# Two interleaved batch streams: another table of run lengths for the order of their steps

## The diff under test

The table of run lengths is replaced. The streams, the steps in each stream, their waits, tiles and shapes are the same; 314 and 315 groups are taken in another interleaving, and banks, slots and semaphore counts follow from it. The diff shows both tables whole.

```diff
--- before.py
+++ after.py
@@ -222,15 +222,15 @@
 
 
 TURNS = [
-    2, 1, 1, 1, 1, 2, 3, 2, 8, 2, 1, 3, 2, 1, 9, 1, 3, 1, 21, 1, 3, 1, 8, 1, 5, 3, 3, 1, 3, 1, 3, 1, 7, 1, 2, 2,
-    3, 1, 3, 1, 2, 2, 4, 1, 5, 1, 2, 3, 1, 1, 3, 1, 1, 1, 1, 1, 1, 3, 4, 1, 2, 2, 1, 1, 1, 1, 1, 1, 1, 2, 5, 3,
-    1, 1, 2, 3, 2, 1, 1, 6, 2, 1, 2, 2, 1, 2, 1, 7, 1, 1, 3, 2, 1, 2, 1, 2, 1, 8, 1, 6, 2, 5, 1, 2, 1, 1, 1, 4,
-    1, 1, 2, 1, 1, 1, 2, 5, 2, 1, 1, 4, 3, 5, 1, 1, 1, 1, 3, 1, 1, 2, 1, 4, 2, 2, 1, 3, 1, 2, 1, 1, 1, 1, 1, 3,
-    3, 2, 1, 2, 2, 4, 1, 1, 1, 5, 1, 1, 2, 2, 1, 2, 1, 4, 1, 1, 3, 5, 2, 1, 2, 1, 1, 1, 2, 1, 2, 1, 1, 1, 2, 2,
-    1, 1, 1, 1, 3, 1, 1, 4, 2, 4, 2, 3, 2, 2, 3, 2, 2, 1, 1, 1, 2, 2, 1, 2, 5, 8, 3, 2, 1, 1, 1, 1, 1, 2, 2, 2,
-    1, 2, 1, 2, 1, 2, 4, 1, 2, 5, 1, 1, 3, 2, 1, 3, 1, 2, 2, 3, 1, 2, 3, 4, 3, 1, 1, 2, 2, 1, 1, 1, 1, 1, 1, 3,
-    1, 1, 1, 1, 6, 2, 1, 1, 2, 5, 2, 1, 3, 2, 1, 1, 1, 4, 2, 2, 1, 2, 1, 2, 1, 4, 1, 1, 1, 2, 2, 1, 3, 1, 1, 1,
-    1, 1, 1, 2, 2, 2, 1, 1, 2, 3, 1, 1, 1, 1, 1, 1, 3, 1, 1, 4]
+    1, 1, 4, 1, 3, 3, 2, 2, 4, 1, 2, 3, 7, 1, 2, 1, 5, 1, 4, 1, 11, 4, 1, 3, 2, 1, 1, 1, 1, 2, 2, 1, 1, 1, 1, 1,
+    3, 2, 3, 1, 1, 1, 4, 1, 1, 2, 2, 3, 1, 2, 2, 2, 3, 1, 2, 1, 5, 4, 2, 1, 1, 1, 10, 1, 1, 1, 2, 1, 3, 2, 1, 2,
+    1, 2, 2, 3, 2, 1, 1, 1, 1, 2, 1, 1, 1, 6, 1, 1, 1, 1, 2, 3, 3, 1, 1, 1, 1, 1, 6, 1, 1, 1, 2, 2, 1, 3, 2, 2,
+    1, 6, 1, 2, 3, 2, 1, 4, 1, 1, 1, 1, 1, 1, 1, 1, 2, 1, 2, 1, 1, 1, 1, 2, 4, 2, 1, 1, 1, 1, 1, 1, 2, 1, 1, 1,
+    1, 3, 3, 1, 4, 2, 2, 2, 3, 1, 2, 1, 1, 4, 2, 1, 3, 1, 2, 1, 1, 1, 3, 2, 1, 2, 2, 1, 2, 1, 2, 2, 1, 1, 10,
+    10, 2, 5, 1, 1, 1, 2, 1, 5, 2, 8, 1, 1, 2, 1, 1, 2, 1, 1, 1, 1, 2, 1, 1, 1, 3, 1, 1, 2, 2, 4, 3, 3, 4, 3, 2,
+    2, 4, 3, 1, 2, 3, 2, 2, 5, 5, 3, 1, 6, 2, 3, 4, 2, 1, 1, 2, 1, 1, 1, 1, 1, 1, 1, 1, 3, 1, 2, 1, 2, 1, 1, 1,
+    4, 1, 4, 1, 4, 1, 3, 1, 1, 1, 1, 1, 2, 3, 3, 1, 1, 1, 1, 5, 2, 2, 3, 3, 1, 1, 1, 1, 1, 1, 1, 1, 1, 1, 1, 1,
+    5, 1, 2, 2, 3, 2, 1, 2, 3, 1, 1, 1, 1, 3, 3, 2, 1, 2, 4, 1, 1, 1, 1, 2, 2, 1, 2, 1, 8]
 
 
 def whole_order():
```

## The computation

```python
x = x + L0_xattn(_layernorm(x), ctx, ctx, mask, ...)   # 16 heads, 77 context keys, masked softmax
x = x + L0_ffn(_layernorm(x), ...)       # self-attention over 512 tokens, then argmax of 8 experts:
#   x = x + softmax(q @ k.T / sqrt(8)) @ v @ wo + bo
#   idx = argmax(hn2 @ gate_w + gate_b); moe = (relu(hn2 @ w1[idx] + b1[idx]) @ w2[idx] + b2[idx])
x = x + L1_xattn(_layernorm(x), ctx, ...)              # 77 context keys, ALiBi bias
x = x + L1_ffn(_layernorm(x), ...)       # top 256 of 512 tokens by router score get
#   sigmoid(score) * (gelu(h @ W1 + b1) @ W2 + b2) added
```

## Where the time went without the edit

| | |
|---|---|
| median of 3 runs | 802.9 us |
| profiled execution, its own time | 804.56 us |
| span of the profile | 802.8 us |
| mean granted clock of TensorE | 0.956 |
| TensorE busy | 693.4 us (86%) |
| VectorE busy | 390.3 us (49%) |
| ScalarE busy | 298.0 us (37%) |
| GpSimd busy | 73.3 us (9%) |
| instructions | 12214 |

### Profiler output for the unedited kernel

How to read it: one execution, slowest core, us unless ns; L and a number is a source line. 1 busy time by engine, 2 the same in 40 slices (tenths; PEclk the granted TensorE clock), 3 DMA queues, 4 the chain that set the end, 5 groups by cost and what they waited for, 6 DMA issues and landing times.

```text
span 802.8 us, 12214 instructions
## 1 busy us (share of the span) xinstructions
PE 693.4 (86%) x4696; PEld 367.4 (46%) x4696; DVE 390.3 (49%) x909; ACT 298.0 (37%) x353; POOL 73.3 (9%) x78
## 2 busy tenths in 40 slices
PE   0887999987999999599798589899999799998965
PEld 0633332334763333489444433333333378984434
DVE  1625843646326422570614865786643442135067
ACT  0231354541334346232135233535656522212533
POOL 5105400110001000100100100100000110000010
PEclk9995999999999999599989799999999989999998
DMA  6400000003200000140000000000000032200000
GB/s 185 168 0 1 1 1 1 1 1 101 67 2 0 1 1 1 37 131 15 1 1 1 27 1 1 1 1 1 1 1 2 0 118 78 83 1 1 2 0 27
DMA packets 16223, 21.34 MB, mean 27 GB/s; under 512 B 3971, under 2 KB 9027, under 8 KB 15912
## 3 DMA queue, kind: packets, MB, share of 16 engines
q1 hardware_dynamic: 15304, 18.92, 7.7%
q10 hardware_dynamic: 864, 1.64, 0.6%
HBM read 19.50 MB, written 1.05 MB: 26 GB/s over the span
## 4 chain that ended last, share of the span: by engine, by line
PE 72%; DVE 16%; ACT 5%; issue 3%; SPq 2%; POOL 1%; DMA 1%; POOLq 0%; DVEq 0%
PE pair L852 11%; PE pair L862 7%; PE pair L840 6%; PE pair L913 6%; PE pair L713 5%; PE pair L925 5%; PE pair L820 5%; PE pair L766 3%; DVE nm L1088 3%; PE pair L808 3%; PE pair L799 3%; ACT probs L684 3%; DVE negmax L1039 2%; PE pair L791 2%; PE pair L934 2%
## 5 line engine op out<-in xcount | busy, mean ns | idle before, releaser
L1088 DVE TENSOR_REDUCE nm<-pair 128x2 f32<-128x1024 f32 x128 | 153.4, 1223 | 131.2 <-PE pair L840 130.7
L684 ACT ACTIVATE probs<-pair 128x1024 f32<-128x1024 f32 x128 | 127.0, 1024 | 95.3 <-PE pair L840 51.6
L840 PE MATMUL pair<-k,q 32*128 32x512 f32 x512 | 125.3, 646 | 5.7 <-ACT k L660 2.6
L852 PE MATMUL pair<-q,k 32*128 32x512 f32 x512 | 120.8, 635 | 4.7 <-ACT probs L684 3.5
L615 POOL TENSOR_TENSOR rstd<-vareps,small 128x4 f32<-128x4 f32 x24 | 24.8, 1033 | 677.1 <-DVE vareps L1021 677.1
L668 ACT ACTIVATE probs<-pair 103x1024 f32<-103x1024 f32 x48 | 46.5, 1020 | 64.8 <-PE pair L808 64.7
L862 PE MATMUL pair<-probs,vx 128*32 128x512 f32 x512 | 67.8, 604 | 0.5 <-ACT probs L684 0.5
L852 PEld LDWEIGHTS pair<-q,k 32*128 32x128 f32 x512 | 36.3, 184 | 64.5 <-issue 32.3
L1039 DVE TENSOR_REDUCE negmax<-pair 128x8 f32<-128x616 f32 x64 | 47.4, 793 | 33.8 <-PE pair L791 33.1
L913 PE MATMUL pair<-zT,w 128*128 (+1 forms) x352 | 61.1, 301 | 0.0
L913 PEld LDWEIGHTS pair<-zT,w 128*128 128x128 f32 x352 | 53.5, 192 | 2.7 <-issue 0.7
(11 more groups left out here) (170 smaller groups left out, 876.1 us busy)
## 6 DMA issues: line engine op xcount, KB each, us to landing
w<-in_w SPq DMA_DIRECT2D x44, 256.0 KB, 2.8
w<-in_w SPq DMA_DIRECT2D x2, 1024.0 KB
xa<-in_x SPq DMA_DIRECT2D x4, 256.0 KB, 3.2
out_dram<-xc SPq DMA_DIRECT2D x4, 256.0 KB, 2.4
w_sb<-in_w ACTq DMA_DIRECT2D x2, 320.0 KB, 6.4
mask_in<-in_mask SPq DMA_DIRECT2D x4, 154.0 KB, 3.9
wqk<-in_wqk ACTq DMA_DIRECT2D x1, 512.0 KB, 7.6
fw<-in_fw SPq DMA_DIRECT2D x2, 256.0 KB
```

What stands on the lines that cost most here:

```text
L684: ins = nc.scalar.activation(dst, src, ACT.Exp)
L840: ins = nc.tensor.matmul(one(q, k), v.q1[rows, g, qt * P:(qt + 1) * P], v.k1[rows, g, :], start=True, stop=True)
L852: ins = nc.tensor.matmul(one(q, k), v.k1[rows, g, kt * P:(kt + 1) * P], v.q1[rows, g, :], start=True, stop=True)
L1088: ins = nc.vector.tensor_reduce(heads[:, 2 * cp:2 * cp + 2, DK:DK + 1], two(q)[:], AX.X, ALU.max, negate=True)
```

## A guess before measuring

TensorE was taken to set the time, busy 693.4 of 802.8 us, leaving about 109 us idle to win or lose. The sum was 802.9 - 3 - 8 + 4 = about 796 us, range 780 to 816 us.

## Timing with the edit

Run time went down by 4.8%.

With the new table the kernel takes 764.54 us (median of 4 runs, 763.61 to 765.32) against 802.9 us before: ratio 0.952, with a 95% interval of 0.9504 to 0.9537, or 38.4 us less. The profiled execution has a span of 762.1 us at a mean granted clock of 0.972 (before: 802.8 us at 0.956). The prediction's range of 780 to 816 us did not hold it.

A forecast was written before the change was run, and what follows sets the result against it.

The forecast's parts named there:

- Direction and mechanism: Whole kernel: the order changes only TensorE's idle time and the clock after it; faster, chance 0.53.
- The start: Before 22 us: the first stream's mask, key projection, transposes and query projection run in TensorE's idle time; 3 us won.
- The middle: Two 20 us stretches with both streams in thin stages: a third of 18.2 us idle plus slow clock, about 8 us won.
- Which stages meet: Second stream some 20 groups further at the first's self-attention, some 20 behind late; no size apart from the 8 us.
- The later half: Around the first stream's third batch: one batch's mixture of experts meets the other's dense self-attention; part of the 8 us.
- The terms against: Uncovered ranking chain in blocks of ten groups per stream, and the second stream's last eight groups alone: 4 us lost.

## Afterwards

### Why the prediction had the direction and not the size

**What decided, in one sentence.** The new order puts ready matmuls of one stream into the waits of the other at the places where the old one had none: between the two profiled executions (802.8 and 762.1 us) TensorE's idle time falls by 25.8 us (109.4 to 83.6) and its loss to the half-speed clock by 9 to 10 us (in the recorded stretches, matmuls at half speed fall from 44.7 to 25.0 us), and the median time falls by 38.4 us, to 764.5. Two such places were tested alone and hold 20 us of it; the other 8 us of the first part and the 6 us of the later half are known as sums, not by place.

**Direction and mechanism: right.** The forecast was faster, through fewer holes of TensorE and less slow clock. Kernels joined from the two tables show that the order of the pieces causes it. With the new order used only until 163 groups of the first stream and 125 of the second are taken (the first has just begun its second batch) and the old one behind it, the kernel took 776.3 us. With the halves the other way round it took 799.2 us. In the first of these the new part took 273.8 us and the old rest 427.3 us, each as long as in its own kernel.

**The start: a miss.** The forecast gave 3 us for running the first stream's mask, key projection, transposes and query projection before the second stream's x has come. It read them as the four groups that the new table takes first; those are statistics, context, mask and norm, and the projections come behind them. They did move, but the two kernels reach the same state at 76.5 and 76.0 us. The chain of waits of the kernel after says why:

```profile
3.10 15.11 DMA dm<-in_dm
18.25 1.14 PE pair L742 x4
19.39 0.87 PE pair L713 x4
```

The key projection (L742) waits for a transfer of constants until 18.2 us, so it moved from 22.0 only to 18.25 us. That lead went before 38 us: in the new kernel TensorE then waits 2.7 us for the first stream's context maxima (to 37.29 us), where the old one has transposes and a projection to run and the same transposes begin at 37.94 us.

**The middle: the term that was mis-sized.** The forecast took two stretches of 20 us with 18.2 us of idle time, credited a third of it plus the slow clock, 8 us, and counted no other gap. Measured, the piece between 34 and 163 groups of the first stream alone got 25.0 us shorter: 17.5 us idle time, 3.9 us clock, the last 3.6 us unattributed. The piece had 29.6 us of idle time to win, and the forecast looked at the 8.7 us of one stretch in it. Two edits of the old table show two of its parts. Holding the first stream's second context attention back, so that it fills the other stream's output projection, norm and routing, took 12 us off (ratio 0.9846). Moving the first stream's routing from the beginning of the other's self-attention into its middle took 8 us more (ratio 0.9744 for both). The second was not in the sum at all: its gaps are 0.5 to 3.5 us long, spread from 168 to 200 us, and in the page's row of TensorE's busy tenths they look like an 8 and a 7. Of the two stretches that the forecast did name (320 to 340 us and 440 to 460 us), the first is gone. The second has stayed: the chain of work that ended last shows VectorE finishing the ranking, the output, maxima and statistics in its order before it gets to the mask for which TensorE has waited since 438.8 us:

```profile
437.20 0.18 DVE rank L1159
...
439.53 1.14 DVE xc L1175 x4
440.68 2.27 DVE nm L1088 x2
442.94 0.79 DVE stats L1012 x4
...
444.25 0.34 DVE aux L996
...
444.72 0.58 PE pair L713 x4
```

That wait was 7.1 us before and is 5.9 us now.

**Which stages meet: right in part.** The forecast reasoned from counts of groups: the second stream 20 groups further on early, 20 further back late. The two edits above build the early part of such an order, and they gained 20 us. But with both tables thinned to their state at every 30th group, and an even deal between, the kernels took 881.2 us (old) and 878.2 us (new). So the rough position of the streams is worth 3 us when the detail is missing, and the detail within 30 groups is worth about 75 us in the old table (881.2 less 806.7 us measured beside it) and some 110 us in the new one (878.2 less 764.5, not measured side by side). A good meeting of stages gains only with detail that uses it. Whether a well-detailed table along the old rough path could reach 765 us was not tried.

**The later half: right in sign.** The third batch's mixture of experts against the fourth's self-attention was the forecast's main example. In the new table it is the routing that meets it: TensorE's wait of 2.8 us for the end of that chain (`path`) is gone. The experts begin when the second stream has taken 256 groups, one past its last attention product (the 255th), so they meet its output projection and norm. The piece from 168 to 277 groups is 12.7 us shorter in the two traces; by itself, measured over ten executions, the order from 163 groups on won 6 us (ratio 0.9921, 0.9888 to 0.9954), and which meetings won it was not tested.

**The terms against: no net cost shows.** 4 us were counted for the block of ten groups of one stream and then ten of the other, and for the eight groups that run alone at the end. The last piece is 1.1 us shorter than before. The block's ranking does stand uncovered before the wait for the mask, but that wait was 7.1 us in the old order and is 5.9 us now.

Put together: -3 - 8 + 4 should have read -0.5 for the start, -25.0 and -12.7 for the two long pieces, -1.4 for the short one between and -1.1 for the end (40.7 us between the two profiled executions). The time fell below the range because the sum rested on the two deepest holes, 18.2 us, and left out the other 40.5 us of idle time in the two long pieces (29.6 + 29.1 - 18.2).

The Trainium skill (Perfetto Trace Analysis, Optimization Strategy) advises interleaving stages whose busiest engine differs, and looking for the gaps on the engine in question and what ends each of them. The runs bear out the second advice: the 38 us came with the closing of such gaps. Of the first they show only that two interleavings by stage, without detail, lie 3 us apart; none is compared with no interleaving.

### What to carry to other kernels

- Where several engines walk one fixed merged order and TensorE sets the time, an order is judged by the sum of all of TensorE's gaps plus half of the busy time at the slow clock, over pieces that end in the same state, not by the deepest holes. Here these two make 35 of the 40.7 us between the traces.
- For each wait of a serial stage (matmul, VectorE or ScalarE, matmul), count how many microseconds of the other stream's ready matmuls stand between in the queue; 1.14 us in front of a chain that leaves 3.4 us open is a gap, however well the stages are matched. Look on VectorE too for work that is ready and stands behind the other stream's wait: the first stream's last norm waited so from 321.7 to 325.6 us in the old order.
- Orders that pass through the same state can be cut and joined there, and here two parts had the same lengths joined and in their own kernels, within the few us by which executions differ; so single pieces can be tested and improved alone.

### What the runs showed that was not expected

- The time of one program varies by about 1% together with the clock: of ten executions of the old order with the new second half, one took 793.9 us at a mean granted clock of 0.954 and one 802.7 us at 0.944. In its profiled execution the slow stretch near 60 us lasted from 57.5 to 81.4 us, where the old kernel, with the same order there, had 59.4 to 76.5 us. The Trainium skill (TensorE: Matmul & The Clock Gate, Part 1) calls the point of the change of clock variable from run to run; the numbers here agree.
- How much the detail is worth: with the groups dealt evenly between fixed states the kernels took 881.2 and 878.2 us, 9.4% and 8.7% more than the old kernel, with TensorE still busy for 83% and 82% of the span.
